# The second layer of a four-sequence fusion network as one program over seven rounds

### What does this kernel compute?

```python
h = concatenate([_L0_tok_ref(...), _L0_txt_ref(...)], axis=1)   # (4, 333, 192)
h = h + _L0_attn_ref(_layernorm(h), ...)                        # 12 heads, integer softmax
h = h + _L0_ffn_ref(_layernorm(h), ...)                         # 16 experts choose 167 tokens each, and a shared one
h = h + _L1_attn_ref(_layernorm(h), ...)
h = h + _L1_ffn_ref(_layernorm(h), ...)

def _L1_attn_ref(x, mu, val_w, val_b, w1, b1, w2, b2, ln_g, ln_b):
    q2 = k2[:, :, None] + 2.0 * xmu + mu2[None, None, :]
    scores = -(q2[..., None] - 2.0 * (xx[:, :, None, :] + muk[:, None, :, :]) + k2[:, None, None, :]) / E
    att = jax.nn.softmax(scores, axis=-1)
    xv = (x @ val_w + val_b).reshape(B, L, K, EOK)
    h = x + einsum('blkm,bmkd->blkd', att, xv).reshape(B, L, E)
    inter = jax.nn.gelu(h @ w1 + b1, approximate=False)
    return _layer_norm(inter @ w2 + b2 + h, ln_g, ln_b)

def _L1_ffn_ref(hidden_states, Wg, W1, b1, W2, b2):            # 8 experts, each token goes to one
    probs = jax.nn.softmax(x @ Wg, axis=-1)
    gate, expert_idx = jnp.max(probs, -1), jnp.argmax(probs, -1)
    h = jax.nn.silu(einsum('td,edf->etf', x, W1) + b1[:, None, :])
    y = einsum('etf,efd->etd', h, W2) + b2[:, None, :]
    return einsum('te,etd->td', one_hot(expert_idx) * gate[:, None], y)
```

### What does the change do?

- The second layer is one program, `second_layer`, without barriers inside. Tokens lie in rows (111 on partitions, 192 features in columns) wherever statistics and sums are made. Each of the four sequences passes through the stages in successive rounds: attention in round i, the MLP of sequence i - 1, the norms of sequence i - 2, and the routing of sequence i - 3; seven rounds in all.
- A sequence's tokens go to a region of 1408 rows for each expert, at a place that needs only the tokens up to that sequence. So the scatter of a sequence starts when it is routed. The regions (12,160 rows, 9.3 MB) are filled with zeros during the text stage.
- All 8 experts' weights are loaded into the chip's memory at the start of the second layer. The blocks address them by a register; rows are the stationary operand of the first product (384 columns), so the hidden rows are turned before the second.
- The expert program of the first layer reads the row tables back itself.
- Text: the groups' first products, scores and projections are interleaved in another order, and most weight loads wait until the word rows have landed.

```diff
 sp.dma_start(v.type0[:, :], m.d["type0"].to_broadcast([WT, D])).then_inc(s_pos, 16)
 sp.dma_start(m.vec[:, :, :], m.d["vecs"]).then_inc(s_c, 16)
-sp.dma_start(m.konst[:, :], m.d["konst"]).then_inc(s_c, 16)
+sp.dma_start(m.konst[:, 0:128], m.d["konst"][:, 0:128]).then_inc(s_c, 16)
 qkv_weights(0, s_wa)
+for s_row in s_rows:
+    sp.wait_ge(s_row, 48)
 sp.dma_start(patches.idx[:, :], m.d["tok_idx"]).then_inc(patches.loaded, 16)
 for l in range(2):
     sp.dma_start(v.lv[:, l, :, :], m.d["txt_lv"][l * Q:(l + 1) * Q, :, :]).then_inc(s_vec, 16)
...
+sp.dma_start(m.konst[:, 128:KCOLS], m.d["konst"][:, 128:KCOLS]).then_inc(s_last, 16)
...
+sp.wait_ge(s_zero, 1)
+fill = xs.rearrange("(p t) d -> p t d", p=128)
+for k in range(5):
+    sp.dma_start(fill[:, 19 * k:19 * (k + 1), :], bc(zeros[:, :], 19, 1)).then_inc(s_fill, 16)
...
+def turn_ctx(i):
+    pe.wait_ge(s_cx, i + 1)
+    turn(lambda r: v.cx[:, r, :], WT, 3, s_t1, (s_cols, C * (i + 1)))
+def turn_norm1(i):
+    pe.wait_ge(s_n1, i + 1)
+    turn(lambda r: v.xn[:, 0, r, :], WT, 3, s_t2, (s_x1, C * (i + 1)))
+pe.wait_ge(s_c, 32)
+turn_rows(0)
+pe.wait_ge(s_x0, C)
+pe.wait_ge(s_wa, 32)
+pe.wait_ge(s_ones, 1)
+qkv(0, (0, 1))
+turn_rows(1)
+qkv(0, (2,))
+pe.wait_ge(s_x0, 2 * C)
+qkv(1, (0, 1))
+turn_rows(2)
+qkv(1, (2,))
+pe.wait_ge(s_x0, 3 * C)
+qkv(2, (0, 1))
+turn_ctx(0)
+qkv(2, (2,))
+pe.wait_ge(s_add, 4)
+pe.wait_ge(s_wm, 64)
+project(0)
+turn_ctx(1)
+turn_norm1(0)
+pe.wait_ge(s_x1, C)
+up(0, range(0, 4))
+project(1)
+up(0, range(4, FC))
+turn_norm1(1)
+for i in range(GL):
+    down(i)
+    if i + 1 < GL:
         pe.wait_ge(s_x1, C * (i + 2))
         up(i + 1, range(0, 4))
     if i + 2 < GL:
-        pe.wait_ge(s_cx, i + 3)
-        turn(lambda r: v.cx[:, r, :], WT, 3, s_t1, (s_cols, C * (i + 3)))
-    if 0 <= i + 1 < GL:
+        turn_ctx(i + 2)
...
-for g in range(1, WTILES):
-    std(s_var0, g + 1, 0, 3, WT, s_std0)
-    copy_qkv(g - 1)
-    affine(g, s_t0, g, emb_g, emb_b, s_x0)
-copy_qkv(WTILES - 1)
+std(s_var0, 2, 0, 3, WT, s_std0)
+copy_qkv(0, (0, 1))
+std(s_var0, 3, 0, 3, WT, s_std0)
+affine(1, s_t0, 1, emb_g, emb_b, s_x0)
+copy_qkv(0, (2,))
+copy_qkv(1, (0, 1))
+affine(2, s_t0, 2, emb_g, emb_b, s_x0)
+exps(0)
+copy_qkv(1, (2,))
+copy_qkv(2, (0, 1))
 act.wait_ge(s_vec, 64)
-for i in range(-2, GL):
+columns(0)
+copy_qkv(2, (2,))
+exps(1)
+columns(1)
+std(s_var1, 1, 1, 3, WT, s_std1)
...
+SLOTROWS = 11 * SLOTB
+XS_ROWS = (E1 - 1) * SLOTROWS + NSB * SLOTB
+EWS = C * FF + FC * D + D
+ROUNDS = B + 3
...
-def mlp(m, name, w1, b1, w2, b2, res, dst, nblk, blk):
...
-def add_rows(m, y_rows):
...
-def attention1(m):
...
-def route(m, xs, xr, slots, gate, owner):
...
-def run_blocks(m, xs, xr, slots, ys, owner):
...
-def experts_one(m, out):
...
     s_g0, s_g1, s_g2, s_g3, s_tn, s_xt, s_up, s_si, s_h, s_dm, s_dt, s_o, s_sc0, s_sc1):
 s_g, s_sc = (s_g0, s_g1, s_g2, s_g3), (s_sc0, s_sc1)
+def load_rows(queue, k):
+    rows_in = y_rows[k].rearrange("(t p) d -> p t d", p=RT)
+    for b in range(B):
+        for r in (slice(0, Q), slice(Q, RT)):
+            queue.dma_start(yr[r, k, ST * b:ST * (b + 1), :], rows_in[r, ST * b:ST * (b + 1), :])\
+                .then_inc(s_yl[b], 16)
...
+def second_layer(m, yr, s_yl, s_fill, xs, ys, out):
...
+sp.dma_start(we[:, e * EWS:(e + 1) * EWS], m.d["e1_w"][e * 128:(e + 1) * 128, :])\
+    .then_inc(s_we, 16)
...
+def load(u):
+    if u >= 4:
+        sp.wait_ge(s_bt, u - 3)
+    rowat = sp.value_load(v.rowat[0:1, u:u + 1], min_val=0, max_val=XS_ROWS - SLOTB)
+    sp.dma_start(v.bx[:, u % 4, :], xs[bass.ds(rowat, SLOTB), :]).then_inc(s_br[u % 4], 16)
+def store(u):
+    sp.wait_ge(s_by, u + 1)
+    sp.dma_start(ys[u * SLOTB:(u + 1) * SLOTB, :], v.by[:, u % 4, :]).then_inc(s_bst[u % 4], 16)
+sp.wait_ge(s_pl, 16 * TILES)
+for u in range(4):
+    load(u)
+for u in range(NSB):
+    if u + 4 < NSB:
+        load(u + 4)
+    if u >= 2:
+        store(u - 2)
+store(NSB - 2)
+store(NSB - 1)
+rows_out = out.rearrange("(t p) d -> p t d", p=RT)
+for b in range(B):
+    sp.wait_ge(s_done, ST * (b + 1))
+    sp.dma_start(rows_out[:, ST * b:ST * (b + 1), :], v.xr[:, ST * b:ST * (b + 1), :])\
+        .then_inc(s_st, 16)
...
+rows = lambda b: slice(ST * b, ST * (b + 1))
+for i in range(ROUNDS):
+    k, q = i - 2, i - 3
+    if i < B:
+        pool.wait_ge(s_n1, i + 1)
+        if i == 0:
+            pool.wait_ge(s_cm, 96)
+        pool.tensor_tensor(v.ht[:, rows(i), :], v.ht[:, rows(i), :], bc(v.gb[:, 1, :], ST, 1), ALU.add)\
+            .then_inc(s_hb, 1)
+    if 0 <= k < B:
+        pool.wait_ge(s_n2, k + 1)
+        pool.tensor_tensor(v.n2[:, :, :], v.n2[:, :, :], bc(v.gb[:, 0, :], ST, 1), ALU.mult)\
+            .then_inc(s_gm, 1)
+        pool.wait_ge(s_gm, k + 1)
+        pool.wait_ge(s_hb, k + 1)
+        pool.tensor_tensor(v.ht[:, rows(k), :], v.ht[:, rows(k), :], v.n2[:, :, :], ALU.add)\
+            .then_inc(s_hn, 1)
+    if 0 <= q < B:
+        if q == 0:
+            pool.wait_ge(s_fill, 80)
+        pool.wait_ge(s_sl, q + 1)
+        for t in range(ST * q, ST * (q + 1)):
+            pool.indirect_dma_start(xs, bass.IndirectOffsetOnAxis(ap=v.slots[:, t:t + 1], axis=0),
+                                    v.xr[:, t, :], None).then_inc(s_pl, 16)
+pool.wait_ge(s_pl, 16 * TILES)
+for u in range(NSB - 4, NSB):
+    pool.wait_ge(s_bst[u % 4], 16 * (u // 4 + 1))
+pool.wait_ge(s_bk, 1)
+for t in range(TILES):
+    pool.indirect_dma_start(v.xr[:, t, :], None, ys,
+                            bass.IndirectOffsetOnAxis(ap=v.back[:, t:t + 1], axis=0))\
+        .then_inc(s_gath[t // ST], 16)
+for s in s_gath:
+    pool.wait_ge(s, 16 * ST)
...
+for i in range(ROUNDS):
+    j, q = i - 1, i - 3
+    chain, late, end = i < B, 0 <= j < B, 0 <= q < B
+    if chain:
+        rows_in(i)
+    if late:
+        pe.wait_ge(s_yf, C * (j + 1))
+        if j == 0:
+            pe.wait_ge(s_cm, 96)
+        up(j, range(0, 2))
+    if chain:
+        pe.wait_ge(s_n1, i + 1)
+        turn(lambda c, t: v.xn[:, t, 0:Q + 1] if c == 0 else v.xn[:, t, Q + 1:2 * Q + 1], s_x,
+             (s_xf, 3 * (i + 1)))
+    if late:
+        up(j, range(2, 4))
+    if end:
+        pe.wait_ge(s_n3, q + 1)
+        turn(lambda c, t: v.xr[:, ST * q + t, c * Q:(c + 1) * Q], s_z, (s_zf, C * (q + 1)))
+    if late:
+        up(j, range(4, FC))
+    if chain:
+        if i == 0:
+            pe.wait_ge(s_cw, 48)
+        first_products(i)
+    if end:
+        logits(q)
+    if late:
+        down(j, 0)
+    if chain:
+        exps(i)
+    if late:
+        down(j, 1)
+    if chain:
+        sums(i)
+    if end:
+        ranks(q)
+    if late:
+        down(j, 2)
+    if chain:
+        pe.wait_ge(s_hh, i + 1)
+        turn(lambda c, t: v.hh[:, t, c * Q:(c + 1) * Q], s_y, (s_yf, C * (i + 1)))
+hold("count", 0, 1, (s_at, 1))
+nc.tensor.matmul(ps[0:RT, bank("count", 0), 0:E1], m.ones[0:RT, 0:RT], v.pre[:, TILES, :],
+                 start=True, stop=True).then_inc(s_cnt, 1)
...
+def block_up(u):
+    wat[u] = pe.value_load(v.wat[0:1, u:u + 1], min_val=0, max_val=(E1 - 1) * EWS)
+    pe.wait_ge(s_bx, u + 1)
+    at = u % 2 * SLOTB
+    for half in range(2):
+        if u >= 2:
+            pe.wait_ge(s_bs, 2 * (u - 2) + half + 1)
+        for c in range(C):
+            k = Q + 1 if c == 0 else Q
+            last = nc.tensor.matmul(ps[:, BU + 2 * (u % 2) + half, 0:FF // 2],
+                                    m.x[0:k, c, at:at + SLOTB],
+                                    we[0:k, bass.ds(wat[u] + (c * FF + half * (FF // 2)), FF // 2)],
+                                    start=c == 0, stop=c == C - 1)
+        last.then_inc(s_bu, 1)
...
+def block_turn(u):
+    for half in range(2):
+        pe.wait_ge(s_bs, 2 * u + half + 1)
+        if u:
+            pe.wait_ge(s_bc, 2 * (u - 1) + half + 1)
+        for f in range(3 * half, 3 * half + 3):
+            last = nc.tensor.transpose(ps[:, BH + half, f % 3 * 128:(f % 3 + 1) * 128],
+                                       v.bh[:, u % 2, f * 128:(f + 1) * 128], m.ident(128))
+        last.then_inc(s_bh, 1)
+def block_down(u):
+    if u:
+        pe.wait_ge(s_by, u)
+    nc.tensor.matmul(ps[:, BD, 0:D], m.ones[0:1, 0:SLOTB],
+                     we[0:1, bass.ds(wat[u] + (C * FF + FC * D), D)], start=True, stop=False)
+    for f in range(FC):
+        if f % 3 == 0:
+            pe.wait_ge(s_bc, 2 * u + f // 3 + 1)
+        last = nc.tensor.matmul(ps[:, BD, 0:D], v.bt[:, u % 2, f, :],
+                                we[:, bass.ds(wat[u] + (C * FF + f * D), D)],
+                                start=False, stop=f == FC - 1)
+    last.then_inc(s_bd, 1)
...
+pe.wait_ge(s_at, 2)
+pe.wait_ge(s_we, 16 * E1)
+columns(0)
+block_up(0)
+columns(1)
+for u in range(NSB + 1):
+    if u + 1 < NSB:
+        block_up(u + 1)
+    if u < NSB:
+        block_turn(u)
+    if u:
+        block_down(u - 1)
+    if u + 2 < NSB:
+        columns(u + 2)
...
-with signals(nc, "patches", "loaded", "gathered", soft=("gathered",)) as (loaded, gathered):
```

(199 more changed lines are left out.)

965 lines of the change are left out of this document (407 added, 558 removed).

### What does the profiler show before the change?

The page is one execution under the profiler, slowest core; times in us unless marked ns, Lnnn a source line. Parts: engine busy times, 40 slices in busy tenths (PEclk is TensorE's granted clock), DMA queues, the critical chain, the costliest instruction groups (busy, mean ns, idle before and its releaser), DMA issues. The chain is left out here.

```text
span 1222.3 us, 13902 instructions
## 1 busy us (share of the span) xinstructions
PE 980.7 (80%) x5382; PEld 684.9 (56%) x5382; DVE 414.1 (34%) x835; ACT 307.7 (25%) x599; POOL 208.7 (17%) x180
## 2 busy tenths in 40 slices
PE   3679998789699998889589999288989872498870
PEld 2557777654333443364278888275544562488760
DVE  3465553221335544149722232033330332011101
ACT  1344444311024444232111111021212211122210
POOL 4871000100000000002335453100000002200014
PEclk9779988966659999569789999678999865598995
DMA  8000000001000000002926561410000012266732
GB/s 193 11 8 10 1 1 1 1 14 30 1 0 1 1 1 2 25 30 71 364 72 242 196 205 18 76 47 1 1 0 1 1 59 87 75 187 188 212 104 64
DMA packets 39520, 79.46 MB, mean 65 GB/s; under 512 B 9397, under 2 KB 28305, under 8 KB 37413
## 3 DMA queue, kind: packets, MB, share of 16 engines
q1 hardware_dynamic: 29845, 70.21, 18.2%
q0 software_dynamic: 9616, 8.44, 3.5%
HBM read 67.53 MB, written 11.05 MB: 64 GB/s over the span
## 5 line engine op out<-in xcount | busy, mean ns | idle before, releaser
L1237 DVE TENSOR_REDUCE a_neg<-ps 111x2 f32<-111x666 f32 x72 | 61.4, 853 | 82.1 <-PE ps L1140 82.1
L1178 ACT ACTIVATE a_p<-ps 111x666 int32<-111x666 f32 x72 | 52.3, 726 | 85.0 <-PE ps L1152 85.0
L1140 PE MATMUL ps<-a_k,a_q 32*111 32x333 f32 x288 | 64.3, 525 | 11.1 <-DVE a_neg L1237 10.9
L2139 PE MATMUL ps<-bk_xt,bk_w 96*128 96x128 f32 x432 | 59.7, 302 | 12.5 <-DMA bk_b<-in_e_b 11.5
L1152 PE MATMUL ps<-a_q,a_k 32*111 32x333 f32 x288 | 65.6, 534 | 2.3 <-ACT a_p L1178 2.0
L2139 PEld LDWEIGHTS ps<-bk_xt,bk_w 96*128 96x128 f32 x432 | 57.1, 214 | 16.5 <-issue 7.6
L1544 PE MATMUL ps<-ex_xa,ex_w 128*128 128x167 f32 x384 | 60.8, 316 | 2.1 <-DVE ex_hidden L1614 1.5
L1544 PEld LDWEIGHTS ps<-ex_xa,ex_w 128*128 128x128 f32 x384 | 57.8, 197 | 4.5 <-DVE ex_xb L1607 2.4
L1597 ACT ACTIVATE ex_silu<-ps 128x501 f32<-128x501 f32 x32 | 18.8, 589 | 148.1 <-PE ps L1552 148.1
L2181 ACT ACTIVATE bk_hidden<-ps,bk_w 128x128 f32<-128x128 f32 x108 | 31.8, 365 | 87.6 <-PE ps L2139 87.6
L1071 PE MATMUL ps<-cen,a_wqk 96*128 96x333 f32 x96 | 46.4, 577 | 7.9 <-DVE cen L1214 7.9
(11 more groups left out here) (300 smaller groups left out, 1859.6 us busy)
## 6 DMA issues: line engine op xcount, KB each, us to landing
ex_w<-in_e_gu SPq DMA_DIRECT2D x16, 1152.0 KB, 10.5
bk_w<-in_e_w SPq DMA_DIRECT2D x18, 579.0 KB
bk_w<-in_e_w SPq DMA_DIRECT2D x18, 576.0 KB
ex_w<-in_e_d SPq DMA_DIRECT2D x16, 576.0 KB, 8.5
txt_w<-in_txt_w SPq DMA_DIRECT2D x4, 576.0 KB
y_rows<-pk_zr SPq DMA_DIRECT2D x2, 999.0 KB
ar_y<-y_rows SPq DMA_DIRECT2D x6, 288.0 KB, 5.0
slot_x<-rt_zeros SPq DMA_DIRECT2D x1, 1728.0 KB, 6.3
```

What stands on the lines that cost most here:

```text
L1140: last = nc.tensor.matmul(ps[0:RT, FRONT + i, 0:SEQ], q[r, n % 4, t * RT:(t + 1) * RT], k[r, n % 4, :], start=True, stop=True)
L1178: nc.scalar.activation(p[:, n % 2, t, 2 * pair:2 * pair + 2, :], ps[0:RT, WEIGH:WEIGH + 2, 0:SEQ], ACT.Relu, bias=127.0 * MANT, scale=LOG2 ...
L1237: nc.vector.tensor_reduce(neg[:, n % 2, t, 2 * pair:2 * pair + 2, DH], ps[0:RT, FRONT:FRONT + 2, 0:SEQ], AX.X, ALU.max, negate=True).then_ ...
L2139: last = nc.tensor.matmul(ps[:, BANKS * u + f // 3, (f % 3) * SLOTB:(f % 3 + 1) * SLOTB], w1[:, u, c * FF + f * 128:c * FF + (f + 1) * 128 ...
```

### How fast was the old version?

| | |
|---|---|
| time, median of 3 runs | 1211.71 us (1209.73 to 1215.34) |
| the profiled execution | 1224.13 us |
| its span, first to last instruction | 1222.3 us |
| mean granted TensorE clock | 0.824 of full |
| busy: TensorE matmul, VectorE, ScalarE, GpSimd | 80%, 34%, 25%, 17% |
| text, patches and first layer | 0 to about 776 us |
| second layer | about 776 to 1222 us |

### Did it help?

Faster: a run takes 6.9% less time than it did.

The changed kernel takes 1127.9 us (median of four, 1124.56 to 1132.42); the kernel before took 1212.1 us beside it (median of four, 1209.73 to 1215.34). The ratio is 0.9306, with a 95% interval of 0.9266 to 0.9346: 84 us saved, where 142 were forecast. In every ratio of this document, runs more than 1.5% above the fastest of the same kernel are left out; they are three of the seven runs of the kernel before beside the experiments (1228.0 to 1231.4 us).

The account below looks back on a forecast made before the run. The prediction held that stages following one another, not a full engine, bound the kernel; savings of 80 (rounds), 20 (ahead of blocks), 30 (blocks), 8 (tail) and 7 (text) sum to about 145 us, giving 1070 us, range 1035 to 1120.

Parts of the forecast that it names:

- The step: In the second layer's 18 blocks: TensorE's work falls from about 6.0 to 4.3 us, 5.5 with waits and addresses; 30 us saved.
- premise that no engine is full where the change acts: Where the change acts, no engine is full; the kernel pays for stages that follow one another.
- Rounds: Second layer's attention, MLP, norms and routing: 234 us become seven pipelined rounds, some 155 us in all; 80 us saved.
- Ahead of the blocks: Before the first block: only the last sequence's three scatters stay behind routing; 30 us become about 10, 20 saved.
- Tail: End of the kernel: the twelve gathers remain, the stage border goes; about 8 us saved.
- Text: Text stage: the first exponential waits for nine copies and VectorE idles 8.1 us; some 7 us saved.

### Why the time fell by 84 us and not by 142

**The main cause of the gain** is that the second layer's stages of four sequences overlap; with that, a smaller amount of work on TensorE sets the time. From the last scatter of the first layer's experts to the last scatter of routed rows the kernel before took 274.1 us and the changed one 186.2. With every sequence's stages run one after the other, and the same 718 TensorE records in the same form, that stretch took 284.6 us and the kernel 1233.5 us, 1.4% longer than before (ratio 1.0137, interval 1.0034 to 1.0240). So 98 us hang on the overlap, and without it nothing of the gain is left. The table splits the stretch, and the 18 blocks, by TensorE. Its trace has two levels of the granted clock, 0.50 and 1.00 (1.2 and 2.4 GHz). Work at full clock is an estimate: busy time at full clock and half of the busy time at half clock; the other half is the loss.

| us | idle | work at full clock | lost to half clock | sum |
|---|---|---|---|---|
| experts' last scatter to last routed scatter, before | 69.3 | 170.3 | 34.5 | 274.1 |
| the same, changed kernel | 47.9 | 125.9 | 12.5 | 186.2 |
| the same, one sequence after the other | 108.8 | 127.9 | 47.9 | 284.6 |
| 18 blocks, before | 13.1 | 103.2 | 13.5 | 129.8 |
| 18 blocks, changed kernel | 12.5 | 115.1 | 2.5 | 130.2 |

Against the run without overlap, the changed kernel does the same work within 2 us and gains by less idle time, as other sequences' products fill the waits, and by less time at half clock; in the middle of the rounds it is 86.8 of 90 us busy at full clock, 2.4 GHz. The Trainium skill, page "TensorE: Matmul & The Clock Gate", section "What's actually happening", puts it that "the default state is throttled, and activity releases the throttle"; the trace agrees, with 1.00 in the packed rounds, and 0.56 in the tail, where no product runs. Against the kernel before, half of the 88 us is less work: 718 records, which stream 134,488 columns in all, stand where 866 with 169,816 stood. Run one sequence after the other, that smaller work earned nothing, since idle time and half clock took back more than it saved. What the overlap would be worth with the old amount of work was not run.

**The main cause of the miss** is the step that put TensorE's work in a block down from about 6.0 to 4.3 us, as four products of 384 columns replace twelve of 128 and six turns are added, and the block to 5.5 us with waits: 30 us of saving were forecast in the blocks, and -0.4 came. The step took fewer products for less work. In the trace every fp32 product of that size stands as two records, and its time goes by the columns streamed: twelve products of 128 columns and four of 384 are 1536 columns either way, and took 2.92 us before (24 records) and 2.85 us after (8 records). With the twelve narrow products put back, and the turns gone, the product took 2.94 us. So the wide form gained 0.1 us (0.2 from start to next work), and its six turns cost 0.82: the work rose, by 11.9 us over 18 blocks at full clock, where the forecast had it fall by 30.

What weights on chip did gain, 11.5 us of waiting for weights over the 18 blocks, was taken by a new wait of 11.9: the rows of the next block are turned behind the second product and copied by VectorE while TensorE stands still, 0.64 us a block. That the blocks came out level is luck: the loss to half clock fell by 11.0 us, a term that the forecast did not have. It took the mean block of 7.0 us for work at full clock and waits, and eleven blocks at full clock took 6.47 us each; in the changed kernel they take 7.03. Its premise that no engine is full where the change acts does not hold in the blocks, where TensorE was busy 116.7 of 129.8 us. Why half clock held over the first three blocks before, and came back for two in the middle, was not tried.

Undoing either cost shows it. Without the turns and their copies, and with a fixed expert's weights in the first product, the stretch from the last routed scatter to the first gather fell by 9.3 us, to 131.6; with the rows turned ahead of the second product it fell by 11.2 us, to 129.7, and the block's period from 7.03 to 6.13 us. Of that 6.13 nothing is a wait, so at this clock no ordering of this form would have brought the forecast 5.5.

The Trainium skill states on the same page, section "Step-by-step: what each phase is for", that one column of the streamed operand enters per cycle, so that a product's time is its number of columns. The trace agrees that columns count, and not products. For the size of one, the measurement decides: with the rows turned ahead, eight records of 384 columns take 1007.23 - 1004.64 = 2.59 us from their start to the next work, 0.84 ns per column and record, which is two cycles of 2.4 GHz and not one, and each such fp32 product is two records.

The other terms:

- **Rounds (80 forecast, 68 came).** That stages of several sequences run side by side held. Rounds of 27 to 30 us were forecast from the chain of one sequence; a full round has a period of 877.81 - 847.83 = 29.98 us (the same product of two rounds). The number was right for another reason, by luck: in the middle rounds TensorE is busy 96% of the time, so its work and not the chain sets them. The term fell short by 12 us. Of those 10.2 are one wait at its head: ScalarE's first copy stood behind loads that only the MLP needs, and with that wait moved behind the first attention round the stretch fell from 186.2 to 176.0 us.
- **Ahead of the blocks (20 forecast, 18.7 came).** The mechanism held: scatters of three sequences are issued while others still compute, so that three of twelve stay behind the last routing, and TensorE's wait fell from 30.56 to 11.78 us.
- **Tail (8 forecast, -0.4 came).** The border between stages was taken for a cost. From the last block's copy to the first gather it is 1088.01 to 1091.02 after and 1183.52 to 1187.41 before: 3.0 and 3.9 us, so 0.9 is all that the border cost; a wait until the last results have landed stays in both. Then twelve gathers are issued 1.66 us apart in both kernels. The last sequence's sums wait, after, until 1117.83 us for gathers of which the last was issued at 1109.44, 8.4 us; before it was 1210.03 for 1205.78, 4.3 us. That takes back more than the border gave, and an end that is 2.9 us shorter behind it (9.4 against 12.3 us) leaves the sum at nothing. Why the landing takes longer was not tried.
- **Text (7 forecast; 9.2 came, to the last scatter of the first layer's experts).** The first exponential starts at 32.3 us rather than 47.3. The size stays open: on one and the same code that stretch varied between 755.4 and 772.9 us in five profiled executions, of the changed kernel and of four variants of its second layer.

The sum: 9.2 + 68.0 + 18.7 - 0.4 - 0.4 = 95.1 us between the profiled executions, 84 between the medians. Had the blocks been put at no gain and the tail at none, the same forecast would have been 1070 + 30 + 8 = 1108 us.

### What carries over to other kernels?

Cost a product by the columns that it streams and the records that it makes, read from one row of the same type in the trace; fewer and wider products saved next to nothing here, and the turns that the new form needs were a full cost. Compare a stage before and after at the same granted clock: a mean over the blocks before (7.2 us) held some at half clock, and against the 6.47 us of those at full clock the new block, at 7.03, is slower. Before weights are kept on chip, ask what the next thing is that a block will wait for: here a copy by VectorE took the place of the load, and doing the turn earlier was worth more (11 us) than the whole change had brought in the blocks. Where stages depend on each other in a chain, run independent chains through them side by side: here that took 61 us of idle time away and, through the clock granted to a TensorE that stopped less, 35 us lost to half clock. It pays together with less work, as packed rounds last as long as their products.

### What did the runs show of the hardware?

The same 718 records of TensorE were busy for 175.8 us in one order and 138.3 us in another, 21% less. Nearly all of that is the granted clock: 95.8 us of the busy time stood at half clock with one sequence after the other, and 25.0 us with the overlap; counted at full clock the two are 127.9 and 125.9 us. The busy share of TensorE therefore does not show such a gain: it was 80% before and 81% after.

An fp32 product whose stationary operand is 128 columns wide took 0.84 ns per streamed column and record at full clock, the same for 384 columns as, within 7%, for 128 (2.75 us from start to next work for 24 records of 128 columns before, 0.90 ns). A turn of 128 columns stands as one record and not two: six took 0.82 us.
